# The second weight's quantisation: ScalarE's late sign passes at other groups of the last direct block, and VectorE's merge of a piece one quad later

### What is the reference?

```python
def _ternary(w):
    scale = jnp.maximum(jnp.mean(jnp.abs(w)), 1e-08)
    return jnp.clip(jnp.round(w / scale), -1.0, 1.0)      # in effect

xn = layernorm(x)                                          # x: (8, 2048, 1024)
h  = gelu(xn @ ternary(W1).T + b1, approximate=False)      # W1: (4096, 1024)
ffn = h @ ternary(W2).T + b2                               # W2: (1024, 4096)
return x + attn(xn) + ffn                                  # attn: a diagonal state space
```

### Which lines change?

The late sign passes stood behind the GELUs of groups 0, 1, 3, 4, 6, 7, 9, 10 and 12, and stand now behind groups 1, 3, 5, 8, 10, 13, 15, 17 and 20. A piece's merge in the quads moves from the end of its own quad to the next quad, behind that quad's first sums and the next quad's `make_u2`; so ScalarE's wait at quad 12 for the fifth merge moves behind its copy for the next quad.

```diff
-SIGN_AT_GROUP = {f: N_IN_QUADS + i for i, f in enumerate(
-    [f for f in range(NF) if f % 3 != 2][:NP - N_IN_QUADS])}
+SIGN_AT_GROUP = {1 + 12 * i // 5: N_IN_QUADS + i for i in range(NP - N_IN_QUADS)}
...
                 for g in range(NG):
+                    if g + 1 < NG:
+                        copy_p1(g + 1)
                     if g == 12:
                         ac.wait_ge(s_q2, 5)
-                    if g + 1 < NG:
-                        copy_p1(g + 1)
...
+                    if g - 1 in QUANT_AT_QUAD:
+                        quant2_below(QUANT_AT_QUAD[g - 1])
                     if g in QUANT_AT_QUAD:
                         quant2_above(QUANT_AT_QUAD[g])
                     dv.wait_ge(s_p4, g + 1)
...
                         set_threshold(tot[:, 2:3], 4, s_th)
-                    if g in QUANT_AT_QUAD:
-                        quant2_below(QUANT_AT_QUAD[g])
```

### Where does the old version spend its time?

The page is one execution under the profiler, slowest core; times in us unless marked ns, Lnnn a source line. Parts: engine busy times, 40 slices in busy tenths (PEclk is TensorE's granted clock), DMA queues, the critical chain, the costliest instruction groups (busy, mean ns, idle before and its releaser), DMA issues.

```text
span 556.9 us, 9419 instructions; the slowest of 8 cores (553.7 to 556.9 us)
## 1 busy us (share of the span) xinstructions
PE 533.3 (96%) x3228; PEld 269.0 (48%) x3228; DVE 392.7 (71%) x579; ACT 293.6 (53%) x357; POOL 108.8 (20%) x115
## 2 busy tenths in 40 slices
PE   5788999999999999999999998999999999999997
PEld 1466777677444444444344443444444444444443
DVE  6788888875699965669996997976747373553833
ACT  3668899998535888877777767322110202011000
POOL 7000000000100097778760000001101101010000
PEclk9699999999999999999999999999999999999999
DMA  7999999959889998722224974039584647354411
GB/s 194 201 266 307 316 296 297 306 174 318 279 253 327 348 343 287 230 77 83 91 89 154 275 230 138 1 86 215 163 213 81 165 110 167 119 118 152 76 77 75
DMA packets 21918, 107.17 MB, mean 192 GB/s; under 512 B 3014, under 2 KB 3014, under 8 KB 14576
## 3 DMA queue, kind: packets, MB, share of 16 engines
q1 hardware_dynamic: 15844, 86.79, 50.2%
q0 software_dynamic: 5728, 19.69, 15.7%
q10 hardware_dynamic: 300, 0.09, 0.1%
HBM read 92.19 MB, written 16.78 MB: 196 GB/s over the span
## 4 chain that ended last, share of the span: by engine, by line
PE 77%; DVE 7%; DVEq 5%; ACT 4%; issue 3%; DMA 3%; SPq 0%; ACTq 0%
PE pX L1483 10%; PE pY L1483 10%; PE pW L1320 8%; PE pQ L1483 7%; PE pW L1483 7%; PE pY L1296 6%; PE pW L1420 4%; PE pX L1420 4%; PE pY L1420 3%; PE pY L1434 3%; PE pQ L1420 3%; PE pX L1434 3%; PE pQ L1434 2%; PE pW L1434 2%; DMA p<-w 2%
## 5 line engine op out<-in xcount | busy, mean ns | idle before, releaser
L632 POOL DMA_DIRECT2D xr<-scr_yw x16 | 13.7, 854 | 210.6 <-ACT xr L852 210.6
L1320 PE MATMUL pW<-woT,yT 128*128 128x512 bf16 x240 | 54.2, 379 | 0.4 <-ACT yws L724 0.4
L962 DVE TENSOR_TENSOR u<-xn,gm 128x1024 bf16<-128x1024 f16 x80 | 49.5, 685 | 0.4 <-issue 0.2
L852 ACT ACTIVATE xr<-xr,sb,sa 128x1024 f32<-128x1024 f32 x16 | 19.9, 1244 | 47.3 <-DMA xr<-x 47.2
L1296 PE MATMUL pY<-PP,u 128*128 128x128 bf16 x640 | 39.5, 222 | 0.7 <-ACT yT L717 0.7
L1296 PEld LDWEIGHTS pY<-PP,u 128*128 128x128 bf16 x640 | 37.2, 100 | 1.1 <-issue 0.8
L1320 PEld LDWEIGHTS pW<-woT,yT 128*128 128x128 bf16 x240 | 22.7, 98 | 25.5 <-issue 0.5
L589 POOL DMA_DIRECT2D scr_yw<-yws x16 | 8.5, 532 | 126.8 <-ACT yws L724 126.8
L846 ACT ACTIVATE fold<-pW 128x512 f32<-128x512 f32 x4 | 2.4, 599 | 53.9 <-PE pW L1483 53.9
L1420 PE MATMUL pW<-xT,w1q 128*128 128x512 f16 x128 | 29.1, 379 | 1.1 <-ACT h L785 1.1
L1420 PE MATMUL pQ<-xT,w1q 128*128 128x512 f16 x128 | 28.9, 379 | 0.6 <-DVE w1q L1044 0.6
(11 more groups left out here) (219 smaller groups left out, 1117.4 us busy)
## 6 DMA issues: line engine op xcount, KB each, us to landing
p<-w SPq DMA_DIRECT2D x16, 1024.0 KB, 5.7
g<-w SPq DMA_DIRECT2D x15, 1024.0 KB, 9.1
kr<-w SPq DMA_DIRECT2D x14, 1024.0 KB, 13.2
gx<-x SPq DMA_DIRECT2D x16, 512.0 KB, 7.8
scr_yw<-yws POOLq DMA_DIRECT2D x16, 512.0 KB, 9.2
xr<-x SPq DMA_DIRECT2D x16, 512.0 KB, 4.7
xr<-scr_yw POOLq DMA_DIRECT2D x16, 512.0 KB, 6.2
out<-xr SPq DMA_DIRECT2D x15, 512.0 KB, 3.3
```

What stands on the lines that cost most here:

```text
L632: gp.dma_start(xr[i][:, :], scr_yw.ap()[e * 128:(e + 1) * 128, :], accum_op=ALU.add).then_inc(d_acc[i], 16)
L852: ac.activation(xr[i][:, :], xr[i][:, :], AF.Identity, bias=sb[:, e:e + 1], scale=sa[:, e:e + 1]).then_inc(s_xs, 1)
L962: dv.tensor_tensor(u[c % 2][k][:, :], xn[c % 4][:, :], gm[k][:, :], ALU.mult)
L1320: inst = te.matmul(pO[i][:, hf * 512:(hf + 1) * 512], yT[i % 2][:, b * 128:(b + 1) * 128], woT[:, q:q + 512], start=(b == 0), stop=(b == 7))
```

### How long did it take before?

| what | value |
|---|---|
| span, slowest core | 556.9 us (cores 553.7 to 556.9) |
| TensorE busy | 533.3 us, 96% |
| VectorE busy | 392.7 us, 71% |
| ScalarE busy | 293.6 us, 53% |
| 245 to 303 us: TensorE, VectorE, ScalarE busy | 56.20, 49.63, 42.76 of 58 us |
| 303 to 360 us: the same | 55.60, 49.23, 38.48 of 57 us |
| late sign passes (`sgm`) waiting for their piece's load | 9.7 us in 8 waits |
| median load of a piece, issue to landing | 5.7 us |
| last late sign pass starts, 128x2048 | 338.18 us, takes 2.01 us |

### What happened to the run time?

Run time went down by 0.64%.

The changed kernel took 557.91 us (median of 19 runs, 556.61 to 604.01), the kernel before 562.15 us (19 runs, 558.85 to 614.52). The ratio is 0.9936, with a 95% interval of 0.9920 to 0.9952: 0.64% faster, about 3.6 us. The ratio goes by fast executions alone: one slow execution after (604.01 us) and four before (580 us and more) are left out of it, but not of the medians. In two later sets of executions the same kernel before took 560.24 and 560.73 us.

The account below looks back on a forecast made before the run. TensorE bounds both places, so only its waits can be won: 2 to 2.9 us in the quads and 1.7 in the last block, together about 4.2, less 0.4. From 558.4 to 562.9 us before, it forecast 556 us, range 552.5 to 561.

Parts of the forecast that it names:

- The quads: First product, from quad 9 on: six quads lose 0.45 us each waiting for u3t; 2 to 2.9 us expected back.
- its loop: Quads: GELU, sign pass, merge, next u3t, next GELU take 6.5 us a turn where TensorE needs 6.05.
- The last direct block: Last 32 groups: 1.7 us lost, 1.09 in one wait for GELUs behind sign passes awaiting loads; spreading recovers it.
- That step: Last direct block: spread out, the sign passes find their pieces loaded, so the 1.7 us loss goes too.
- The slack of the second product: Between second fold's end and the product needing it: 4.24 us, all but used up as TensorE comes 4.2 us sooner.
- The strongest way to a slower time: Second product's first quad: late loads and signs at group 20 push VectorE's sums back 6 us; then about 563 us.

### Why was the prediction right, and what it had only in part?

It forecast 556 us (552.5 to 561) and within 2%; 557.91 us was measured, 0.64% faster. In this part a quad is one of 16 stretches of the first product, the last direct block is its last 32 groups, and a merge is the step (`quant2_below`) that joins a piece's positive part and its signs.

**The main cause of the outcome** is two gains of TensorE's waits, in neighbouring stages, that add up because both parts of the change are there. On cores that started their quads in time the quads went from 99.7 to 97.4 to 98.3 us (about 2.1), and the last direct block from 55.5 to 57.0 down to 55.25 us on every core (about 1.3 at the median). 2.1 + 1.3 is 3.4 us, against 3.6 measured. That the two meet so closely is in part luck: the sum is that of cores in time, and the metric goes by the slowest core, which was a late one in the profiled execution after. Each part was run alone. With the late sign passes alone the block came to 55.25 us and the quads stayed as they were: 0.14% faster, its interval from 0.32% faster to 0.05% slower. With the merge alone the quads won their 2 us, but the block grew to 59.9 us at the median, and the kernel was 0.44% slower: the first late sign pass waited up to 4.6 us for a load issued later, and GELUs stood behind it.

**The quads: size right, cause half right.** The prediction said that TensorE loses 0.45 us in each of six quads because VectorE comes late with the sum `u3t`, and that 2 to 2.9 us would come back, because the merge would no longer wait for signs just being made. The size is right, at its lower end: five of the six losses are gone, and the sixth grew. But with the merge left in place and the sign pass put earlier, so that the merge never waited, the quads went only to 98.6 us: about half of the 2.1. The traces put the other half down to VectorE's own passes beside the sums of the first weight that GpSimd makes for the quads. Where a merge met one of them at its old place it took 1.46 to 1.64 us and not 0.75, and the positive part 2.17 to 2.19 and not 1.28. In the traces these passes end nearly as if they began only when GpSimd's pass had ended: in that run a positive part that began at 257.75 beside a GpSimd pass from 257.76 to 258.86 ends at 259.94, 1.08 us after it. The prediction put the merge's 1.47 us into its loop as it stood and did not name this stretch. At the new place the merge takes 0.75 to 1.40 us and the positive part behind it 1.27; GpSimd's next pass takes the delay (1.83 us against 1.31 before), and TensorE shows no wait for GpSimd. VectorE's turn is 6.06 us, TensorE's 6.05. So the size came out right in part by luck: the new place also shortens what the prediction had taken as given.

The Trainium skill, SBUF — State Buffer, section "SBUF: two separate sides", says that a VectorE operation in a two-port mode, or one with two inputs in SBUF beside a GpSimd operation that reads SBUF, shares a port pair with GpSimd as an exclusive lock: the one that starts first has it for its whole instruction, and the other waits. The trace agrees: the pass beside GpSimd's 1.10 us took 2.19, its own 1.28 and 0.91 more. The two starts, 257.75 and 257.76, are too close to say from this row which came first.

**The last direct block: right, but for one step.** The prediction said that 1.7 us are lost there because GELUs queue behind sign passes that wait for loads, and that all of it goes when the sign passes are spread. It took the 1.7 us from the slowest core, on which the block came to 57.0 before and 55.25 after. Other cores had less to lose, 0.2 to 1.6 us. That step holds only in part: the prediction said that spread out, the sign passes find their pieces loaded. With the new groups alone they do, but for one wait of 0.56 us on one core; with the whole change they still waited 7.3 us in all on the slowest core, and TensorE did not wait.

**The slack of the second product: right.** The prediction said that 4.24 us of slack before a product would be all but used up, since the last merge keeps its time while TensorE comes sooner. On the cores that were in time 0.6 to 2.0 us of it was left; on the three that were late in the first quads the product came 0.2 to 0.7 us late from start to start, 0.7 on the slowest. The strongest way to a slower time, these sums overrun by several microseconds, came only in that small form.

**Not foreseen: the first quads.** In the profiled execution three of eight cores lost 1.8 to 2.7 us in the first quads, where ScalarE stands at absolute sums of pieces that land late. This hides the gain on the slowest core of that execution (556.4 us against 556.9). It is not the changed instructions: it stands ahead of them, and came on three cores with the sign passes alone (0.9 to 2.4 us). The one profile of the kernel before has none, with no core above 556.9 us; but in 6 of its 24 other executions below 565 us whose cores are on record the slowest core took 560 us or more. Where those cores lost it no trace shows, so whether late first quads are as frequent before stays open. In the changed kernel the slowest core took 555.0 us or more in all 18 such executions, where the cores in time took 551.8 to 553.8 in the profiled one; so some core seems to lose time nearly each time. One new cost is seen besides, on all eight cores: piece 6's load, which waits for a merge that now comes later, holds VectorE 1.26 to 2.27 us in quad 14 (1.35 on the slowest core), and TensorE loses 0.6 to 1.6 us from start to start in quad 15 (0.71 on the slowest core), where 0.41 was lost before.

### What carries over to other kernels?

A step that is put off a stage frees the stage that it leaves and delays what waits for its end: the load that reuses its buffer, and all behind it. So look what the delayed load feeds, and space that out in the same change; here the delay alone made the kernel slower, and with the spacing it paid. And a duration in a busy row isn't fixed work: compare the same instruction's shortest time in the trace, see which engine's pass it overlaps, and place it where the other engine has the time to wait.

### What did the runs show of the hardware?

A merge of 128x512 words on VectorE took 0.75 us alone and up to 1.64 us where it met one of GpSimd's sums; a positive part of 128x2048 took 1.28 and up to 2.20. The six traces show a plain rule for the merges from 235 to 312 us. All 199 that began while a GpSimd sum had been running took longer by what was left of that sum, less 0.2 us. All that met none, or began 0.06 us or more ahead of one, took 0.75 us, and then it was GpSimd's sum that took longer: 1.47 to 1.65 us where it takes 1.09 alone. Behind a positive part a GpSimd sum took 1.83 us. Moving the instruction a few microseconds decided which of the two engines paid.
